# A pause after every indirect transfer instead of after every second one

## The chip, the cores and the metric

The kernel runs on one core of a Trainium2 chip. The metric is the device time of one execution in microseconds (us). Five engines work side by side and meet only at semaphores: TensorE (PE, whose weight loads are listed as PEld), VectorE (DVE), ScalarE (ACT), GpSimd (POOL) and SyncE (SP). SP, ACT and POOL also issue transfers, which the 16 DMA engines carry out.

## The reference

The input is 8 batches of 256 rows of 256 numbers, 2048 rows in all. The whole is two rounds of attention and expert layer, each on layer-normalised rows with the result added to x:

```python
x = x + attn_a(layernorm(x), w_qkv, w_out, q_gain)      # 16 heads of 16, rotary on half of them, causal
x = x + ffn(layernorm(x), ...)
x = x + attn_b(layernorm(x), Wqkv, Wproj, bproj)        # no mask
x = x + ffn(layernorm(x), ...)                          # the same weights
return x

def ffn(x, ...):
    flat = x.reshape(2048, 256)
    logits = flat @ router_w
    _, idx = top_k(logits + router_bias, 4)             # 4 of 64 experts for each row
    score = softmax(logits)[idx]; score = score / score.sum()
    comb = zeros(2048, 64).at[row, idx].set(score)
    g = silu(einsum('nd,edf->nef', flat, wg)); u = einsum('nd,edf->nef', flat, wu)
    routed = einsum('ne,nef,efd->nd', comb, g * u, wd)  # only 4 experts of a row count
    shared = (silu(flat @ swg) * (flat @ swu)) @ swd    # for every row
    return routed + shared
```

## The kernel before, in words

The rows lie in SBUF as 16 tiles of 128 rows (`X`). Each engine has a program of its own, written out by hand in the order in which it works; there are two rounds, `r` = 0 and 1, in every one of them. A round is: projection of queries, keys and values; attention by batch; the router and the shared expert; the experts; and the addition of their results.

Each of the 2048 rows goes to 4 of 64 experts, so there are 8192 pairs of row and expert. DVE works out for each pair a slot (`slot`, by groups of 4 tiles, `place`) in a table in device memory, in which each expert has tiles of 128 slots. Then:

- **Scatter** (line 531 to 540, POOL). For each of 16 tiles and each of the 4 choices `k`, one indirect transfer writes the tile's 128 normalised rows (`xn_all`) to their slots of the table `xd`: 64 transfers in a round. Every fourth tile waits for its slots. In round 0 the last batch is normalised on POOL after 8 of them.
- **Experts.** When all 64 have landed (line 557), POOL loads `xd` in pairs of tiles (`load_rows`), 8 ahead. TensorE turns them (line 924), multiplies them by the experts' weights (lines 941 and 953), ACT and DVE work between, and POOL and ACT store the results to the table `yd`. TensorE has before that the shared expert (`shared_in`, `shared_out`, lines 868 and 877), the last of whose work comes just before the first pair.
- **Gather** (line 573 to 582, POOL). After the last store of `yd` has landed, for each batch 8 indirect transfers read the rows of `yd` by slot into a ring of 16 buffers (`gring`): 64 in a round. From the 17th on, each waits until DVE has used its buffer (`g_used`). DVE multiplies each by its score and adds it to `X` (`combine`, line 1265).
- In round 0 the gather runs beside the projection of round 1: after the 8 additions of a batch DVE takes its statistics, ACT normalises it, TensorE projects it, ACT and DVE split the result in three bf16 parts (lines 983, 1298, 1303), and SP stores them (`store_parts`, line 374, 8 transfers a batch) and loads the stacks of finished batches (line 382). In round 1 the gather is the last stage, and SP stores the rows of a tile pair to `out` as they are done (line 440).

A **pause** (`pause`, line 448) is a memset of an otherwise unused tile of 128x128 on POOL that counts up a semaphore, and a wait of POOL for that count. POOL runs its instructions in order, so whatever stands behind a pause waits for it. The edited loops call it after every second indirect transfer (`k % 2`, `m % 2`): 32 pauses in each of the four stages, 128 in all.

Of the kernel before, what the change touches and what calls it, by code (L numbers as in the profile page):

```python
# [78 lines left out]
def build(nc, t):  # L79
    with ExitStack() as ctx:  # L80
# [363 lines left out]
        def _(pool):  # L444
# [3 lines left out]
            def pause():  # L448

                pauses[0] += 1  # L450
                pool.memset(pause_at[:, :], 0.0).then_inc(paused.sem, 1)  # L451
                pool.wait_ge(paused.sem, pauses[0])

            for r in range(2):
# [37 lines left out]
                def normal_rows(b):  # L492

                    tiles, nth = slice(b * TB, b * TB + TB), (4 if r == 0 else 0) + b + 1
                    pool.wait_ge(*ve_ready(r, nth))
                    pool.tensor_tensor(rstd[:, tiles], ve[:, tiles], mhalf[:, tiles], ALU.pow).then_inc(rstd_ready.sem, 1)
                    pool.wait_ge(*rstd_ready(r, nth))
                    for i in range(b * TB, b * TB + TB):
                        pool.tensor_scalar(xn_all[:, i, :], X[:, i, :], mv[:, i, 0:1], rstd[:, i:i + 1],
                                           ALU.subtract, ALU.mult).then_inc(rp_ready.sem, 1)  # L500
                    pool.wait_ge(*rp_ready(r, b * TB + TB))
# [29 lines left out]
                for i in range(NT):  # L531
                    if r == 0 and i == TB:
                        normal_rows(B - 1)
                    if i % 4 == 0:
                        pool.wait_ge(*slot_ready(r, i // 4 + 1))
                    for k in range(K):
                        pool.indirect_dma_start(xd[:, :], bass.IndirectOffsetOnAxis(ap=slot[:, i, k:k + 1], axis=0),  # L537
                                                xn_all[:, i, :], None).then_inc(scattered.sem, 16)
                        if k % 2:
                            pause()  # L540


                def load_rows(s):
# [29 lines left out]
                for b in range(B):  # L573
                    for m in range(TB * K):
                        n = b * TB * K + m
                        if n >= GRING:
                            pool.wait_ge(*g_used(r, n - GRING + 1))
                        pool.indirect_dma_start(gring[n % GRING], None, yd[:, :],  # L578
                                                bass.IndirectOffsetOnAxis(ap=slot[:, b * TB + m % TB, m // TB:m // TB + 1], axis=0)
                                                ).then_inc(g_in[n % GRING].sem, 16)  # L580
                        if m % 2:
                            pause()

        @block.tensor
        def _(pe):
# [1207 lines left out]
```

## Time and profile before

| | |
|---|---|
| median of 3 runs | 1098.67 us (1094.42 to 1099.07) |
| the profiled execution | 1098.67 us, its span 1097.1 us, mean granted clock of TensorE 0.914 |
| busy: PE, DVE, ACT, POOL | 82%, 64%, 43%, 48% of the span |
| round 0's scatter, first issue to first row load | 249.5 to 344.4 us |
| round 0's experts, to the first gather | 344.4 to 492.8 us |
| round 0's gather | 492.8 to 582.9 us |
| round 1's scatter, first issue to first row load | 766.7 to 859.3 us |
| round 1's experts, to the first gather | 859.3 to 1004.5 us |
| round 1's gather, to the end | 1004.5 to 1097.1 us |

A row of a timeline reads: start in us, duration in us, engine, line, operation, what is written and what is read, and in brackets the idle time of the engine before it with what ended that. "Issue" is idle time in which the engine waited for nothing that the profile shows. The duration of an indirect transfer on POOL is that of its issue; its bytes land later.

### The profile page before, as it was taken

To read this page: it belongs to the slowest core of one execution; us is meant where nothing else is said; L and a number is where in the kernel's file an instruction comes from. 1 tells how busy PE (TensorE), PEld (TensorE's weight loads), DVE (VectorE), ACT (ScalarE), POOL (GpSimd) and SP (SyncE) were. 2 spreads that over 40 slices of the span, in tenths; PEclk is the share of its full clock that TensorE was granted. 3 is DMA by queue.
4 is the path that set the end of the run, shared out by engine and by line. 5 is a ranking of instruction groups with operands and counts; after the bars stand their busy time and mean duration, and the time that the engine had idled before them with its cause. 6 is when DMAs were issued, how large, how long until landed. Compare 5 with 4: busy or idle time off the path is not lost.

```text
span 1097.1 us, 23883 instructions
## 1 busy us (share of the span) xinstructions
PE 898.3 (82%) x7450; PEld 678.7 (62%) x7450; DVE 705.0 (64%) x2262; ACT 466.8 (43%) x978; POOL 522.3 (48%) x703
## 2 busy tenths in 40 slices
PE   6995999998777989996886799998787799998510
PEld 5773666667665877865665355557676677786410
DVE  6888888867941566445655899938882366544533
ACT  3653665651101555643644588852110355562000
POOL 3001254337776333317882343329877633333776
PEclk9997999998999999997888699998898999999855
DMA  8386999909997998843588788407624599873443
GB/s 271 59 159 129 200 246 242 276 3 287 274 248 231 281 278 283 253 133 110 129 183 188 116 117 117 59 1 173 206 92 139 171 299 304 267 241 103 125 117 109
DMA packets 159164, 197.87 MB, mean 180 GB/s; under 512 B 17376, under 2 KB 137696, under 8 KB 155872
## 3 DMA queue, kind: packets, MB, share of 16 engines
q1 hardware_dynamic: 118688, 111.40, 44.4%
q0 software_dynamic: 22848, 68.18, 19.6%
q10 hardware_dynamic: 17504, 16.78, 4.5%
q8 instruction: 60, 0.98, 0.4%
q14 instruction: 64, 0.52, 0.2%
HBM read 132.86 MB, written 90.18 MB: 203 GB/s over the span
## 4 chain that ended last, share of the span: by engine, by line
PE 20%; POOL 12%; DMA 6%; issue 5%; DVE 3%; SPq 3%; ACT 1%; POOLq 0%; DVEq 0%; ACTq 0%
POOL xd L537 6%; PE ps L941 4%; POOL spill L578 3%; PE ps L621 3%; PE ps L724 3%; DMA spill<-yd,slot 3%; PE ps L709 3%; PE ps L953 2%; PE ps L924 2%; POOL tables L578 1%; POOL pause_at L451 1%; PE ps L845 1%; DMA yd<-tmp 1%; SPq L374 1%; PE ps L735 1%
## 5 line engine op out<-in xcount | busy, mean ns | idle before, releaser
L983 ACT ACTIVATE tmp<-ps 128x256 f32<-128x256 f32 (+1 forms) x344 | 156.3, 477 | 93.4 <-PE ps L924 41.3
L1113 ACT ACTIVATE tmp<-ps 128x384 f32<-128x384 f32 (+1 forms) x256 | 135.0, 544 | 60.7 <-PE ps L712 37.4
L537 POOL DMA_INDIRECT xd<-big,slot x128 | 127.2, 994 | 47.8 <-issue 19.5
L489 POOL COPY arena<-negmax 24x2048 bf16<-24x2048 bf16 x32 | 60.5, 1890 | 133.4 <-ACT negmax L983 91.3
L621 PE MATMUL ps<-arena 96*128 96x256 bf16 (+1 forms) x512 | 98.4, 279 | 16.2 <-DVE tmp L1337 7.2
L578 POOL DMA_INDIRECT spill<-yd,slot x96 | 94.9, 989 | 33.1 <-issue 13.1
L709 PE MATMUL ps<-arena 120*128 120x256 bf16 (+1 forms) x512 | 101.2, 265 | 0.5 <-ACT tmp L1113 0.2
L1337 DVE TENSOR_REDUCE tmp<-ps 128x2 f32<-128x512 f32 x128 | 81.8, 684 | 11.5 <-PE ps L621 11.4
L1690 DVE COPY tmp<-ps 128x256 f32<-128x256 f32 x128 | 52.2, 422 | 55.5 <-PE ps L953 29.8
L555 POOL DMA_DIRECT2D yd<-tmp x64 | 25.7, 402 | 122.1 <-DVE tmp L1690 95.0
L1334 DVE CUSTOM_DVE_ANT_0 masked<-ps,hide 128x128 bf16<-128x128 f32 (+1 forms) x256 | 76.2, 352 | 11.8 <-PE ps L621 11.6
L1155 ACT ACTIVATE tmp<-ps 128x512 f32<-128x512 f32 x24 | 14.3, 597 | 161.4 <-PE ps L868 161.4
L1680 DVE SCALAR_TENSOR_TENSOR tmp<-tmp,ps 128x128 f32<-128x128 f32 x128 | 36.7, 286 | 71.0 <-ACT tmp L1191 70.4
L1265 DVE SCALAR_TENSOR_TENSOR X<-spill,comb,X 128x256 f32<-128x256 f32 x96 | 44.8, 483 | 56.7 <-DMA spill<-yd,slot 56.6
L621 PEld LDWEIGHTS ps<-arena 96*128 96x128 bf16 x512 | 38.4, 101 | 68.2 <-issue 24.2
L924 PE MATMUL ps<-ident,big 128*128 128x128 f32 x512 | 72.9, 286 | 9.0 <-issue 6.5
L650 PE MATMUL ps<-xt,weights 128*128 128x256 f32 x256 | 70.2, 435 | 11.1 <-ACT xt L983 10.6
L724 PE MATMUL ps<-tmp 128*32 128x256 f32 (+1 forms) x1024 | 74.8, 365 | 0.1
L877 PE MATMUL ps<-swd,tmp 128*128 128x256 f32 x192 | 53.0, 438 | 23.4 <-DVE X L1648 23.4
L650 PEld LDWEIGHTS ps<-xt,weights 128*128 128x128 f32 x256 | 54.9, 220 | 26.0 <-ACT xt L983 17.1
L924 PEld LDWEIGHTS ps<-ident,big 128*128 128x128 f32 x512 | 56.4, 144 | 21.6 <-issue 17.7
L941 PE MATMUL ps<-tmp,spill 128*64 128x128 f32 x1024 | 67.8, 275 | 1.7 <-DMA spill<-in_we 1.7
(199 smaller groups left out, 1951.0 us busy)
## 6 DMA issues: line engine op xcount, KB each, us to landing
big<-xd POOLq DMA_DIRECT2D x128, 256.0 KB, 4.8
arena<-parts SPq DMA_DIRECT2D x192, 128.0 KB, 5.8
xd<-zero SPq DMA_DIRECT2D x8, 2048.0 KB, 14.3
spill<-in_we SPq DMA_DIRECT2D x128, 128.0 KB, 3.2
yd<-tmp POOLq DMA_DIRECT2D x64, 256.0 KB, 3.6
yd<-tmp ACTq DMA_DIRECT2D x64, 256.0 KB, 3.7
arena<-in_we SPq DMA_DIRECT2D x14, 1024.0 KB, 6.6
yd<-zero SPq DMA_DIRECT2D x8, 1024.0 KB, 23.4
```

The source lines that it names most:

```text
L537: pool.indirect_dma_start(xd[:, :], bass.IndirectOffsetOnAxis(ap=slot[:, i, k:k + 1], axis=0), xn_all[:, i, :], None).then_inc(scattered.s ...
L578: pool.indirect_dma_start(gring[n % GRING], None, yd[:, :], bass.IndirectOffsetOnAxis(ap=slot[:, b * TB + m % TB, m // TB:m // TB + 1], ax ...
L621: mm = pe.matmul(bank[:, at:at + keys], qs[i][0:KR, h, tt * P:(tt + 1) * P], ks[i][0:KR, h, 0:keys], start=True, stop=True)
L650: mm = pe.matmul(ps[1 + side][:, j * S:(j + 1) * S], wqk[r][:, c, col:col + P], xt[:, c, :], start=(c == 0), stop=(c == KC - 1))
L709: mm = pe.matmul(bank[:, kb * S:kb * S + S - q0], ks[i][0:KM, h, kb * P:(kb + 1) * P], qs[i][0:KM, h, q0:S], start=True, stop=not causal(r))
L724: mm = pe.matmul(ps[4][32 * j:32 * j + VW, g % 2 * S + q0:g % 2 * S + S], vb[b % 3][:, kb, h, :], prob[h % 8][:, kb * S:kb * S + S - q0], ...
L924: mm = pe.transpose(ps[s % 2][:, c * 2 * P + tt * P:c * 2 * P + tt * P + P], xpair[s % XRING][:, tt, c * P:(c + 1) * P], ident[:, :])
L941: mm = pe.matmul(ps[2 + j % 2][FF * tt:FF * tt + FF, part * P:(part + 1) * P], w[:, tt, c * 2 * FF + part * FF:c * 2 * FF + part * FF + FF ...
L983: return act.activation(dst, src, ACT.Copy)
L1113: act.activation(prob[h % 8][:, 0:n], ps[2 + h % 2][:, 0:n], ACT.Exp).then_inc(exp_ready.sem, 1)
L1334: ins = dve.tensor_tensor_reduce(masked[:, h % 2, tt * P:tt * P + tt * P + P], bank[:, tt * P:tt * P + tt * P + P], hide[:, P - tt * P:2 * ...
L1337: ins = dve.tensor_reduce(mx[:, 0:TB, h], bank[:, :].rearrange("p (t n) -> p t n", t=TB), AX.X, ALU.max, negate=True)
```

## The change

In both loops the condition on the pause goes, so that POOL pauses after every indirect transfer: 256 pauses where there were 128. Nothing else differs.

```diff
--- before.py
+++ after.py
@@ -536,8 +536,7 @@
                     for k in range(K):
                         pool.indirect_dma_start(xd[:, :], bass.IndirectOffsetOnAxis(ap=slot[:, i, k:k + 1], axis=0),
                                                 xn_all[:, i, :], None).then_inc(scattered.sem, 16)
-                        if k % 2:
-                            pause()
+                        pause()
 
 
                 def load_rows(s):
@@ -578,8 +577,7 @@
                         pool.indirect_dma_start(gring[n % GRING], None, yd[:, :],
                                                 bass.IndirectOffsetOnAxis(ap=slot[:, b * TB + m % TB, m // TB:m // TB + 1], axis=0)
                                                 ).then_inc(g_in[n % GRING].sem, 16)
-                        if m % 2:
-                            pause()
+                        pause()
 
         @block.tensor
         def _(pe):
```

## Rows read from the trace of the kernel before

**Rows 1.** The page, part 4: the chain's shares of the span by engine.
```profile
PE 20%; POOL 12%; DMA 6%; issue 5%; DVE 3%; SPq 3%; ACT 1%; POOLq 0%; DVEq 0%; ACTq 0%
```

**Rows 2.** POOL's scatter issues of round 0 by line: idle before them, times.
```profile
  issue: 9.7, 32
  DVE slot L1556: 8.6, 1
  POOL pause_at L451: 8.3, 30
```

**Rows 3.** The same of round 1's scatter.
```profile
  POOL pause_at L451: 10.1, 31
  issue: 9.8, 32
```

**Rows 4.** Timeline of PE: the first expert matmuls of both rounds.
```profile
347.82 0.63 PE L924 MATMUL ps<-ident,big 128*128 128x128 f32 x4 [3.79 <-issue]
...
862.48 0.63 PE L924 MATMUL ps<-ident,big 128*128 128x128 f32 x4 [2.70 <-issue]
```

**Rows 5.** Timeline of POOL: the first row loads of both rounds.
```profile
344.39 0.78 POOL L546 DMA_DIRECT2D big<-xd  x1 [2.74 <-DMA xd<-big,slot]
...
859.32 0.78 POOL L546 DMA_DIRECT2D big<-xd  x1 [1.92 <-DMA xd<-big,slot]
```

**Rows 6.** POOL's gather issues of round 1 by line: idle before them, times.
```profile
  POOL pause_at L451: 8.4, 31
  issue: 8.2, 27
...
  DVE X L1265: 1.5, 5
```

**Rows 7.** Timeline of POOL and of DVE: the last gather, the last addition.
```profile
1089.37 0.95 POOL L578 DMA_INDIRECT tables<-yd,slot  x1 [0.30 <-issue]
...
1092.24 0.48 DVE L1265 SCALAR_TENSOR_TENSOR X<-tables,comb,X 128x256 f32<-128x256 f32 x1 [0.70 <-DMA tables<-yd,slot]
```

**Rows 8.** The chain in order of time, 560 to 612: start us, us, what.
```profile
569.72 8.39 DMA spill<-yd,slot
...
582.53 1.15 DVE arena L1303
...
600.46 3.74 DMA parts<-tmp
```

**Rows 9.** The pause's memset by line: duration ns min/median/max, first and last start.
```profile
L451 POOL MEMSET pause_at<- x128: 218/219/255, 252.0 to 1090.3; 128x128 f32 x128
```

**Rows 10.** Timeline of POOL in round 0's scatter: start us, us, what, idle before.
```profile
291.19 0.96 POOL L537 DMA_INDIRECT xd<-big,slot  x1 [0.30 <-issue]
...
292.65 0.96 POOL L537 DMA_INDIRECT xd<-big,slot  x1 [0.28 <-POOL pause_at L451]
293.92 0.96 POOL L537 DMA_INDIRECT xd<-big,slot  x1 [0.30 <-issue]
```

**Rows 11.** Landings of round 0's gathers, us from issue.
```profile
DMA to landing us min/median/max: 2.7/3.0/11.1
```

**Rows 12.** Windows: busy us of PE, PEld, DVE, ACT, POOL, granted clock, DMA share.
```profile
345.00:348.00 3.00, 0.18 (x2) 0.21 (x3) 0.00 (x0) 0.00 (x0) 1.75 (x4) 1.00 0.68 184
348.00:350.00 2.00, 1.00 (x7) 0.76 (x6) 0.00 (x0) 0.60 (x1) 1.60 (x3) 0.82 0.86 260
350.00:352.00 2.00, 1.75 (x9) 1.35 (x8) 0.00 (x0) 1.14 (x2) 1.45 (x4) 0.50 0.81 266
```

**Rows 13.** Timeline of POOL and of DVE: a long issue beside a subtraction.
```profile
566.15 1.83 POOL L578 DMA_INDIRECT spill<-yd,slot  x1 [0.27 <-POOL pause_at L451]
...
565.93 1.22 DVE L1303 TENSOR_TENSOR tmp<-tmp 128x1024 bf16<-128x1024 f32 x1
```

**Rows 14.** The page, part 5: the issues by line, busy us, mean ns.
```profile
L537 POOL DMA_INDIRECT xd<-big,slot x128 | 127.2, 994 | 47.8 <-issue 19.5
...
L578 POOL DMA_INDIRECT spill<-yd,slot x96 | 94.9, 989 | 33.1 <-issue 13.1
```

## The prediction

> **What bounds the kernel now.** I read the page first: its chain of work that ended last, then that chain in order of time, then GpSimd's (POOL's) instructions in the four stages that hold the edited loops, then TensorE at the ends of those stages.
>
> The chain gives POOL 12% of the 1097.1 us span, second only to TensorE's 20% [rows 1]. The indirect transfers are issued by POOL in four stages of 64: the scatter of round 0, the gather of round 0, the scatter of round 1, the gather of round 1. The question is in which of them the time between two issues reaches the end.
>
> *Scatter stages.* POOL never waits for data inside them: of the 64 issues of round 0, 32 follow "issue" gaps, 30 follow a pause, and only the first waits for DVE's slots [rows 2]. Round 1 is alike [rows 3]. Behind them TensorE stands idle: 3.79 us before its first expert matmul in round 0, 2.70 us in round 1 [rows 4], because POOL's first load of expert rows is released by the landing of the last scatter [rows 5]. So the last issue sets when the expert stage starts, in both rounds, with no slack.
>
> *Gather of round 1.* Again only pauses and issue gaps between issues [rows 6]; the five that the trace puts down to DVE have the ordinary 0.30 us before them. The last gather starts at 1089.37, and DVE's last addition at 1092.24 follows its landing; after it only the store of the last rows is left [rows 7]. No slack.
>
> *Gather of round 0.* The chain runs through gather 55 of 64 (569.72), which took 8.39 us to land where 3.0 is the stage's median [rows 8, 11], then DVE's last split of a batch (582.53), then SyncE's queue of stores and loads, which begins there and issues without a gap until 600.46, and one landing of 3.74 us. This stage is bound by the gathers up to the 55th and by SyncE's queue behind it.
>
> **The change, part by part.** It removes nothing and moves nothing. It adds a pause after each indirect transfer that had none: 32 in each stage, 128 in all. A pause is a 128x128 memset, 219 ns [rows 9], and a wait for its own increment. Queued behind that wait on POOL is the next indirect transfer, and for that one wait the row loads, or DVE's additions; no other engine waits for the pause itself.
>
> What one pause costs is a difference of two kinds of step that the trace has. Unpaused, transfer to transfer, start to start: 291.19 to 292.65 holds a pause and is 1.46 us; 292.65 to 293.92 holds none and is 1.27 us [rows 10]. So a pause costs some 0.19 us, not its 0.22 us plus a wait, since it takes the place of the 0.30 us gap that an unpaused issue shows. By means of each stage:
> - scatter, round 0: 0.22 + 8.3/30 − 9.7/32 = 0.194 us, x32 = 6.2 us [rows 2, 9]
> - scatter, round 1: 0.22 + 10.1/31 − 9.8/32 = 0.240 us, x32 = 7.7 us [rows 3, 9]. The wait after a pause is longer there, 0.33 us in the mean against 0.28. I don't know whether new pauses meet that too: 6.2 if none does, 7.7 if as many as now. I take 7.0.
> - gather, round 1: 0.22 + 8.4/31 − 8.2/27 = 0.187 us, x32 = 6.0 us [rows 6, 9]
> - gather, round 0: the same 0.19 us, but only the 27 new pauses ahead of gather 55 are on the chain: 5.1 us. The bounds are wide, since that gather's landing was 5.4 us longer than the median. If the shift lets it land beside less traffic, the cost falls to 5.1 − 5.4 = −0.3 us; if it meets the longest landing of the stage, 11.1 us [rows 11], it is 5.1 + 2.7 = 7.8 us. DVE's work (its splits, statistics) is triggered by the same gathers and moves with them, and so do the stores it collides with; so I take 5.1.
>
> Other work in those loops: the normalisation of the last batch in round 0, after 8 scatters, comes 4 x 0.19 = 0.8 us later, which the transposes of it have room for (TensorE doesn't wait for it now; if that cover were gone it would cost 0.8 us, inside the range). The slot numbers are ready before they are asked for, and a slower POOL only adds to that. The weights of the first experts are requested by SyncE in parallel and are earlier, not later, against the rows.
>
> *The clock.* TensorE will be idle 6.2 us longer before the first expert matmul of round 0 and about 7 us longer in round 1. Before: granted clock 1.00 (2.4 GHz) up to 348, 0.82 to 350, 0.50 (1.2 GHz) to 352 [rows 12]. So after 3.79 us of idling there is already a stretch at the lower level. With 10 us of idling the lower level may reach from the first matmul on. The nearest row: TensorE's 2 us at 0.50 held 1.75 us of matmuls, which at the full level is about half, 0.9 us [rows 12]. So from 0 (the row loads, not TensorE, set the pace of those first pairs) to about 1 to 2 us a stage. I take 0. The Trainium skill (TensorE: Matmul & The Clock Gate, What's actually happening) says that an idle TensorE is gated down to 1.2 GHz and starts its next work there; by that the sum would be 1 to 2 us higher in each round, and no row here has an idle stretch of this length at this place.
>
> Sum: 6.2 + 5.1 + 7.0 + 6.0 = 24.3 us. The profiled execution took 1098.67 us, span 1097.1 plus 1.6 around it, and it is also the median of the three runs. 1098.7 + 24.3 = 1123.0 us, 2.2% slower.
>
> **Rivals.**
> - *Round 0's gather is hidden.* SyncE's queue and DVE's backlog, or a kinder landing of gather 55, take up the delay. For it: DVE has several additions in a row near the end of the stage, and the 5.4 us of excess landing. Against: the chain goes through a gather, not through DVE's backlog. Time 1123.0 − 5.1 = 1117.9 us.
> - *More than the sum.* The restart at the lower clock in both rounds (2 to 4 us), or gather 55 landing later (2.7 us). Time 1126 to 1130 us.
> - *No change.* The pauses overlap with something that POOL would have waited for. For it: nothing in the four stages; there POOL's idle time is only pauses and issue gaps. Time 1098.7 us.
> - *Faster: POOL's issues or their landings are now in each other's way.* Spaced wider, each issue would meet fewer of DVE's long instructions and each transfer fewer packets. What there is to win: issues longer than the common 0.96 us (scatter) and 0.95 us (gather), as 1.83 us at 566.15 beside DVE's 1.22 us subtraction at 565.93 [rows 13], come to 127.2 − 128 x 0.96 and 94.9 − 96 x 0.95 [rows 14], 8.0 us over 224 issues, so some 9 us over all 256; and 5.4 us at gather 55 on the chain. With all of these 14.4 us given back the kernel would still be 24.3 − 14.4 = 9.9 us slower, at 1108.6 us. It decides only if over 24.3 + 5.5 = 29.8 us were recovered; then the time would be under 1093.2 us. The Trainium skill (SBUF — State Buffer, SBUF: two separate sides) says that GpSimd can't write the descriptors of its transfers while a DVE instruction holds the port pair that the two share. The trace agrees in the rows quoted, and by that rule the memset itself can be held up likewise, so that a pause wins nothing.
>
> **How the numbers follow.** What a measurement of this kernel can tell from no change is about 0.5%, 5.5 us. Chances: the forecast 0.73 (1119 to 1126), gather of round 0 hidden 0.13 (1116 to 1119), more than the sum 0.10 (1126 to 1130), no change 0.02, faster 0.02. Time: 1123.0 us. The bounds of the sum are 6.2 + 6.2 + 6.0 − 0.3 = 18.1 us (1116.8) and 6.2 + 7.7 + 6.0 + 7.8 = 27.7 us (1126.4), with 2 us of clock 1128.4. Range 1116 to 1128, which leaves out less than 2 in 10, the spread of the runs before (1094.4 to 1099.1) being as wide as it is. Slower 0.96, the same 0.02, faster 0.02.
>
> **What would show each step.** In the changed kernel the memset group has 256 entries at 0.22 us; every step from one indirect transfer to the next is 1.44 to 1.46 us (none of 1.25 to 1.27), so 64 scatters span 97 us instead of 91, and 64 gathers of round 1 span 91 us instead of 85. TensorE's idle time before its first expert matmul is about 10 us in each round, and the expert stages themselves keep their 148.4 and 145.2 us. Wrong, if: a pause beside another pause costs more or less than 0.19 us (a steady step other than 1.45 us); the transfers take another 0.96 us; the landings in round 0's gather change by more than 3 us; or the low-clock stretch after the idling grows the expert stage.

## The result, and the profile after

The changed kernel took 1131.84 us in the median (the undisturbed runs 1128.94 to 1133.81), the kernel before 1096.55 us over its four runs (1093.51 to 1099.07). The ratio is 1.0319, with a 95% interval of 1.0276 to 1.0362: slower by 35 us. (One of the four runs of the changed kernel was disturbed, 1746 us; it is out of the ratio but stands in the median, which without it is 1129.87 us.) Run again later, with more runs of the kernel before beside it, the ratio was 1.0269 (1.0223 to 1.0314), 30 us. The profiled execution took 1126.66 us, span 1125.1 us, 28 us more than that of before.

The page of the changed kernel, the chain's shares by engine and the costliest issues by line:

```profile
PE 20%; POOL 14%; DMA 5%; issue 4%; DVE 3%; SPq 2%; ACT 1%; POOLq 0%; DVEq 0%; ACTq 0%
...
L537 POOL DMA_INDIRECT xd<-big,slot x128 | 128.0, 1000 | 46.9 <-POOL pause_at L451 36.0
...
L577 POOL DMA_INDIRECT spill<-yd,slot x96 | 99.0, 1032 | 33.2 <-POOL pause_at L451 22.8
```

POOL has 14% of the chain where it had 12% [rows 1]. POOL's idle time before its indirect issues, by what ended it: the scatter of round 0, then that of round 1, then the gather of round 1 (us, times), and last the memset's own row (duration ns min/median/max):

```profile
  POOL pause_at L451: 17.2, 62
...
  POOL pause_at L451: 18.8, 62
  issue: 1.1, 1
...
  POOL pause_at L451: 16.8, 62
  DMA yd<-tmp: 2.2, 1
  DVE X L1263: 1.0, 1
...
L451 POOL MEMSET pause_at<- x256: 218/218/248, 253.0 to 1118.3; 128x128 f32 x128
```

The alternation of [rows 2, 3, 6] is gone: "issue" gaps have all but vanished, and 62 waits after a pause stand in their place: 0.28 us each in round 0's scatter, 0.30 in round 1's, 0.27 in the gather. There are 256 memsets of the same 218 ns as in [rows 9]. Two issues in a row of round 0's scatter, as in [rows 10]:

```profile
346.14 0.96 POOL L537 DMA_INDIRECT xd<-big,slot  x1 [0.28 <-POOL pause_at L451]
...
347.61 0.96 POOL L537 DMA_INDIRECT xd<-big,slot  x1 [0.28 <-POOL pause_at L451]
```

Every step is now 1.46 us; the one of 1.27 us is no more. The first row loads on POOL and the first expert matmuls on TensorE, for [rows 5] and [rows 4]:

```profile
352.19 0.78 POOL L545 DMA_DIRECT2D big<-xd  x1 [1.94 <-DMA xd<-big,slot]
...
875.88 0.78 POOL L545 DMA_DIRECT2D big<-xd  x1 [1.92 <-DMA xd<-big,slot]
...
355.24 1.09 PE L922 MATMUL ps<-ident,big 128*128 128x128 f32 x4 [5.84 <-issue]
...
879.12 1.09 PE L922 MATMUL ps<-ident,big 128*128 128x128 f32 x4 [7.47 <-issue]
```

TensorE idles 5.84 and 7.47 us where it idled 3.79 and 2.70; in the second profile of the changed kernel it is 10.77 and 10.18 us. The end of the kernel, for [rows 7]: the last gather and the last addition.

```profile
1117.35 0.95 POOL L577 DMA_INDIRECT tables<-yd,slot  x1 [0.27 <-POOL pause_at L451]
...
1120.24 0.48 DVE L1263 SCALAR_TENSOR_TENSOR X<-tables,comb,X 128x256 f32<-128x256 f32 x1 [0.90 <-DMA tables<-yd,slot]
```

The lengths of the stages, in us, read from the timelines. A stage of indirect transfers is from its first issue to its 64th. The growth is the mean over the kernels of this study that have all pauses of 128 columns in that stage (three, four for the last gather) less the mean over those with the pauses of before in it (three, two for the last gather), so that it doesn't rest on two profiles:

| stage | before | after | after, run again | growth, means | term of the sum |
|---|---|---|---|---|---|
| round 0's scatter | 91.0 | 97.3 | 99.0 | 7.2 | 6.2 |
| round 0's gather | 89.2 | 97.5 | 98.6 | 8.9 | 5.1 on the chain |
| from it to round 1's scatter | 184.7 | 180.3 | 182.3 | −2.2, not settled | (in the 5.1) |
| round 1's scatter | 89.6 | 97.3 | 97.7 | 7.4 | 7.0 |
| round 1's gather | 84.9 | 93.4 | 94.0 | 8.2 | 6.0 |
| expert stage, round 0 | 148.4 | 145.5 | 147.4 | inside its spread | 0 |
| expert stage, round 1 | 145.1 | 148.1 | 148.9 | inside its spread | 0 |

The growths add to 7.2 + 8.9 − 2.2 + 7.4 + 8.2 = 29.5 us. (The interval after round 0's gather is 183.1 to 184.7 us in four kernels with half the pauses or none in that gather, and 180.3 to 182.7 in the three with all of them at 128 columns. But in the kernels below with all pauses at other widths it is 180.2 to 184.5 us, so that a gain there is not shown.)

### The profile page after: what moved, and what is told of

Its sections match the earlier page's. It is cut to its first block and busy times, and to the rows that moved or that the text cites. A ratio compares the mean times of both kernels' runs of the same rounds, so it can differ in the third digit from the quotient of the medians.

```text
span 1125.1 us, 24059 instructions
## 1 busy us (share of the span) xinstructions
PE 906.6 (81%) x7450; PEld 685.9 (61%) x7450; DVE 706.6 (63%) x2262; ACT 465.3 (41%) x978; POOL 554.8 (49%) x831
## 5 line engine op out<-in xcount | busy, mean ns | idle before, releaser
L577 POOL DMA_INDIRECT spill<-yd,slot x96 | 99.0, 1032 | 33.2 <-POOL pause_at L451 22.8
L875 PE MATMUL ps<-swd,tmp 128*128 128x256 f32 x192 | 59.8, 480 | 23.4 <-DVE X L1646 23.4
L922 PEld LDWEIGHTS ps<-ident,big 128*128 128x128 f32 x512 | 57.3, 146 | 27.2 <-issue 24.3
```

The source lines that it names most:

```text
L577: pool.indirect_dma_start(gring[n % GRING], None, yd[:, :], bass.IndirectOffsetOnAxis(ap=slot[:, b * TB + m % TB, m // TB:m // TB + 1], ax ...
L922: mm = pe.transpose(ps[s % 2][:, c * 2 * P + tt * P:c * 2 * P + tt * P + P], xpair[s % XRING][:, tt, c * P:(c + 1) * P], ident[:, :])
```

## The experiments

**Each loop alone.** The first has the changed kernel's scatter and the gather of before, the second the reverse.

```diff
-                        if k % 2:
-                            pause()
+                        pause()
```

> The new pauses in the two scatter stages alone, the gather as before. Theory A (a pause costs the same everywhere; the measured 34.6 us over 128 new pauses are 0.27 us each): +17.3 us, ratio 1.016. Theory B (the step price of 0.19 us holds where DVE adds nothing to X beside the issues; the excess is in the gather, where DVE's additions fall on the start of the issues, since two steps of 1.44 us are as long as the 2.87 us from an issue to its addition): 64 x 0.19 to 0.24 = +12 to +14 us, ratio 1.011 to 1.013, each scatter stage 6.3 to 7.7 us longer, the two gather stages as before (89.2 and 84.9 us from first to last issue).

1115.13 us, ratio 1.0137 (1.0099 to 1.0176), +15.1 us. Scatter stages 98.6 and 97.2 us, gather stages 88.5 and 85.1 us.

```diff
-                        if m % 2:
-                            pause()
+                        pause()
```

> The new pauses in the two gather stages alone, the scatter as before. Theory A (0.27 us for each pause everywhere): +17.3 us, ratio 1.016. Theory B (collisions of DVE's additions with the issues): more than half of the whole, +20 to +22 us, ratio 1.018 to 1.020; runs of issues of 1.1 to 1.2 us instead of 0.95, each with an addition that started up to 0.2 us before it; first to last issue of round 1's gather 93 us or more, where the step price alone gives 90.9.

1116.73 us, ratio 1.0136 (1.0092 to 1.0179), +15.0 us. Scatter stages 91.2 and 90.8 us, gather stages 97.4 and 93.3 us. So the loops cost the same by the clock on the wall, and together they make the 2.7% of the second comparison. The halves are equal, against B, whose 1.018 for the gather lies just above the interval. Their sum is 30 us and not A's 34.6, but A's 1.016 for each is inside both intervals. In the stages the gather did grow more (8.2 and 8.4 us) than the scatter (7.7 and 7.6). Runs of long issues, as B wants, were there: 8 of over 1.0 us in the last gather, where the kernel before has one, its first. Here are three of those of the changed kernel, each with the addition beside it (start, duration, engine, line):

```profile
1029.93 0.48 DVE L1263 SCALAR_TENSOR_TENSOR X<-spill,comb,X 128x256 f32<-128x256 f32 x1 [1.14 <-DMA spill<-yd,slot]
1030.10 1.13 POOL L577 DMA_INDIRECT spill<-yd,slot  x1 [0.27 <-POOL pause_at L451]
...
1031.60 0.48 DVE L1263 SCALAR_TENSOR_TENSOR X<-spill,comb,X 128x256 f32<-128x256 f32 x1 [1.18 <-DMA spill<-yd,slot]
1031.73 1.18 POOL L577 DMA_INDIRECT spill<-yd,slot  x1 [0.27 <-POOL pause_at L451]
...
1033.22 0.48 DVE L1263 SCALAR_TENSOR_TENSOR X<-spill,comb,X 128x256 f32<-128x256 f32 x1 [1.14 <-DMA spill<-yd,slot]
1033.40 1.14 POOL L577 DMA_INDIRECT spill<-yd,slot  x1 [0.27 <-POOL pause_at L451]
```

Each addition starts 0.13 to 0.18 us ahead of an issue, and the issue takes 1.13 to 1.18 us instead of 0.95. Of the next three rows the first two are an addition that began only 0.02 us ahead and its issue, which kept its 0.95 us. The third is the 18th gather, with an idle gap of 0.99 us before it and no cause in the profile but an addition long done:

```profile
1048.60 0.48 DVE L1263 SCALAR_TENSOR_TENSOR X<-tables,comb,X 128x256 f32<-128x256 f32 x1 [0.83 <-DMA tables<-yd,slot]
1048.62 0.95 POOL L577 DMA_INDIRECT spill<-yd,slot  x1 [0.27 <-POOL pause_at L451]
...
1050.77 0.95 POOL L577 DMA_INDIRECT spill<-yd,slot  x1 [0.99 <-DVE X L1263]
```

**A shorter pause.** The memset writes 16 columns in place of 128, in all four stages.

```diff
-                pool.memset(pause_at[:, :], 0.0).then_inc(paused.sem, 1)
+                pool.memset(pause_at[:, 0:16], 0.0).then_inc(paused.sem, 1)
```

(in the changed kernel)

> A pause after every indirect transfer in all four stages, but its memset writes 16 columns instead of 128. Theory A (the excess belongs to the number of pauses, their waits and instructions): the memset falls from 0.22 to about 0.11 us, so 34.6 - 256 x 0.11 = +6.4 us, ratio 1.006, with the spread of the changed kernel and issues of 1.1 to 1.2 us in the gather. Theory B: the step is 0.95 + 0.11 + 0.27 = 1.33 us, a pair 2.66 us, so that an issue starts 0.2 us ahead of the addition as in the kernel before: no long issues in round 1's gather, its 63 steps 84 us. The sum: 256 pauses with 0.11 us less than now, 24.3 - 28.2 = -4 us against the kernel before, ratio 0.996, because the kernel before has 128 pauses of the wide sort.

1107.76 us, ratio 1.0057 (1.0029 to 1.0085), +6.3 us. The memset was 0.126 us, not 0.11, and the step 1.35 us. The last gather was 86.0 us from first to last issue, with no long issue after its first: B's picture of that stage. But the whole came out where A had it (1.006; B's 0.996 is outside the interval). B's sum was wrong: an average step of 1.35 us is that of before, too (1.255 and 1.44), so that nothing was to be won, and the stages came out 3.2, 2.3, 1.4 and 1.0 us above the means of the kernels with the pauses of before, the single gap of 0.7 us among it.

**No pause at all.**

```diff
-                        if k % 2:
-                            pause()
...
-                        if m % 2:
-                            pause()
```

> No pause in any of the four stages. Theory A (0.27 us a pause): 128 pauses less, -34.6 us, ratio 0.968. Theory B (0.19 us a pause, no collisions at a step of 1.255 us, since the addition starts 0.36 us after the next issue but one has started): -24 us, ratio 0.978, every step 1.25 to 1.27 us, first to last issue 80 us in the scatter and 79 us in the gather of round 1. Theory C (the pauses hold something back that then takes longer: the issues' length or their landing grows without them): the issues lengthen over 0.96 us or the landings over 2.8 us, and less than 20 us is won.

1085.79 us, ratio 0.9865 (0.9820 to 0.9909): 14.9 us faster than before, the fastest version of the study. The four stages shrank by 5.8, 5.2, 7.5 and 5.7 us, 24.2 in all: 0.19 us a pause in the mean, 0.16 to 0.23 by stage. Theory C is out: issues and landings in the last gather keep their length. But some 9 us did not reach the end. The first row load of round 0 in this kernel, and TensorE before the expert stage of round 1:

```profile
341.84 0.78 POOL L544 DMA_DIRECT2D big<-xd  x1 [5.65 <-DMA xd<-big,slot]
...
846.12 3.69 PE L873 MATMUL ps<-swd,tmp 128*128 128x256 f32 x16 [2.82 <-DVE X L1644]
849.65 0.60 PE L920 MATMUL ps<-ident,big 128*128 128x128 f32 x4
```

In round 0 the load waited 5.65 us for the landing of the scatter (2.74 in [rows 5]), and 2.7 of the 5.8 us were gone. In round 1 TensorE no longer idles before its first expert matmul: at 849.65 it comes straight from the shared expert, whose last product started at 846.12. The rows were asked for at 844.30. So there it is TensorE's own work that sets the start, where before it had 2.70 us to spare [rows 4]. The rows had landed at 847.41, so that this cost 2.2 us. Round 1's expert stage was 5.6 us longer in all (150.7 us); what the other 3.4 us are is open.

**The changed kernel again.**

> The changed kernel once more, unaltered, against more runs of the kernel before. The two halves alone gave 1.0137 and 1.0136. Theory A (the loops' costs add up and the 3.2% first measured holds too few runs of the kernel before): ratio 1.026 to 1.028, about +29 to +31 us. Theory B (the two loops' pauses make each other worse, as through the lower clock after longer idling): ratio 1.031 to 1.034 again, and the profile shows stages that are longer than in the two halves.

1134.04 us beside a kernel before of 1101.58 us (11 runs), ratio 1.0269 (1.0223 to 1.0314), +29.6 us. Theory A holds: the halves add up, the four stages are within 1.2 us of those of the halves, and B's lowest ratio, 1.031, is at the very edge of the interval. The changed kernel's own time has hardly moved, 1131.8 to 1134.0; it is the kernel before whose medians are 1096.6, 1102.6, 1101.6 and 1099.3 us in the four sets of runs of this study.

**The last stage alone.**

```diff
-                        if m % 2:
+                        if m % 2 or r == 1:
                             pause()
```

> The new pauses in the last stage alone, round 1's gather: 32. By steps alone 6.0 us; by the profiles of the two kernels that have all pauses in this stage, 93.3 and 93.4 us from first to last issue against 84.9: +8.4 us, ratio 1.0077. If only +6 us or less is found (1.0055), the last stage does not pass its length to the end in full. The other three stages and the expert stages keep their lengths within 3 us either way.

1115.23 us, ratio 1.0115 (1.0071 to 1.0159), +12.7 us. The stage itself was 92.2 us, 7.2 longer, with one long issue beside its first. The time is larger than the stage's growth, and the interval (7.8 to 17.5 us) holds the 8.4 that was expected. The profile can't explain the rest: it was taken on the fastest of the six runs, 1106.57 us, 7.9 us above the profile before, and for that one the stage's growth is enough.

This profile shows something else. Its scatter stages are those of the kernel before, yet TensorE did not idle before the experts: 0.0 us in round 0 and 0.20 us in round 1. In round 0 the rows landed at 347.89 us and TensorE took them up at 350.35, since its shared expert had not ended. From 267 to 297 us its granted clock was 0.89, where the kernel before had 1.00; in the two profiles of the changed kernel it was 0.89 and 1.00, and there the idle time was 5.84 and 10.77 us. So the slack of TensorE ahead of the experts differs by some 5 us between executions of the same kernel, and the granted clock before it differs too.

**The width of the pause as a probe.** What did the long issues hang on? If a held issue is one that begins inside an addition, then the length of a step decides, and not in one direction. In the next four kernels only the number of columns of the memset differs, all with a pause after every transfer. The edit is that of the tile for 256, 480 and 160 columns; for 96 the memset writes `pause_at[:, 0:96]`.

```diff
-        pause_at = sb("pause_at", [P, 128])
+        pause_at = sb("pause_at", [P, 256])
```

> A pause after every transfer, memset of 256 columns (about 0.32 us by 0.22 at 128 columns and 0.50 at 480). Theory step price alone: a step of 0.95 + 0.32 + 0.27 = 1.54 us in the gather, 63 steps of round 1's gather 97 us; whole kernel 24 + 256 x 0.10 = +50 us. Theory collision (an addition starts 2.87 us after its gather's issue and runs 0.48 us; an issue that begins inside it is held up to its end): two steps are 3.08 us, which is inside 2.87 to 3.35, so every issue of round 1's gather is held: with d the holding, d = 3.35 + d - 3.08 - 2d, d = 0.13, issues of 1.08 us instead of 0.95, step 1.67 us, 63 steps 105 us. Scatter steps are 1.56 us by either.

1165.18 us, ratio 1.0566 (1.0481 to 1.0651), +62.3 us. The last gather: 102.8 us, 30 long issues of 64. Steps alone gave 97 us, the collision theory 105 with every issue held. Two issues and their additions:

```profile
1080.89 0.48 DVE L1263 SCALAR_TENSOR_TENSOR X<-spill,comb,X 128x256 f32<-128x256 f32 x1 [1.18 <-DMA spill<-yd,slot]
1081.16 1.04 POOL L577 DMA_INDIRECT spill<-yd,slot  x1 [0.27 <-POOL pause_at L451]
...
1082.55 0.48 DVE L1263 SCALAR_TENSOR_TENSOR X<-spill,comb,X 128x256 f32<-128x256 f32 x1 [1.18 <-DMA spill<-yd,slot]
1082.80 1.07 POOL L577 DMA_INDIRECT spill<-yd,slot  x1 [0.27 <-POOL pause_at L451]
```

> A pause after every transfer, memset of 480 columns (0.50 us). Step price alone: a step of 1.72 us, 63 steps of round 1's gather 108.4 us. Theory collision: two steps are 3.44 us, after the end of the addition at 3.35, so nothing is held: issues of 0.95 us again, step 1.72, the same 108.4 us. So the collision theory says that the issues are long at 256 columns and short at 16 and at 480; the rival that a longer pause or more instructions lengthen the issues says that they are longest here. Whole kernel about 24 + 256 x 0.28 = +96 us.

1209.21 us, ratio 1.0965 (1.0895 to 1.1036), +106 us. The last gather: 110.9 us at steps of 1.74 us, 3 long issues. So the issues are long at 256 columns and not at 480, though the pause is longer there: the collision theory's mark. For the two, and for 96 columns, the group of the last gather's issues into one of the two tiles (duration ns min/median/max), in the order 96, 256, 480:

```profile
L577 POOL DMA_INDIRECT tables<-yd,slot x16: 951/952/961, 1042.1 to 1115.1; - x16
...
L577 POOL DMA_INDIRECT tables<-yd,slot x16: 954/1075/1203, 1064.4 to 1147.8; - x16
...
L577 POOL DMA_INDIRECT tables<-yd,slot x16: 952/954/963, 1112.8 to 1202.4; - x16
```

> A pause after every transfer, memset of 96 columns: by 0.126 us at 16, 0.218 at 128 and 0.326 at 256 columns about 0.19 us, 0.03 less than in the changed kernel. Both theories give a step of 1.415 us in the gather, two steps 2.83 us. Collision theory: an issue now starts 0.04 us before the addition that used to come ahead of it (2.87 us), so no issue of round 1's gather is long and its 63 steps take 63 x 1.415 + 0.7 = 90 us (93.2 to 94.0 in the kernels with 128 columns); whole kernel +18 to +22 us, ratio 1.016 to 1.020. Step price alone: the runs of long issues stay as they are, 92 us, ratio 1.021.

1123.13 us, ratio 1.0209 (1.0154 to 1.0264), +23 us. The last gather was 90.0 us, as forecast, with no long issue beside its first. The time is at the step theory's 1.021, but the interval holds both theories' and decides nothing; the stage does.

> A pause after every transfer, memset of 160 columns, about 0.245 us. Two steps are 2.93 us. Collision theory: each issue begins about 0.06 us or more after the start of an addition and is held by about 0.15 us, from the first to the last gather and not only in short runs: most issues of round 1's gather 1.05 to 1.15 us, its 63 steps 63 x (1.465 + 0.15) + 0.7 = 102 us; whole kernel +45 to +50 us, ratio 1.041 to 1.046. Step price alone: 63 x 1.465 + 0.7 = 93 us plus the 1.5 us of the changed kernel's long issues, whole kernel 30 + 256 x 0.027 = +37 us, ratio 1.033.

1146.48 us, ratio 1.0429 (1.0384 to 1.0475), +47 us. The time is what the collision theory gave, but not for its reason: the last gather was 94.3 us with 6 long issues, where a steady run of them and 102 us had been forecast. 39 of its issues began inside an addition, but 34 of these within 0.09 us of its start, and they kept their 0.95 us. I had the threshold wrong. Over the last gathers of seven kernels (before, the changed one twice, 96, 160, 256 and 480 columns) every issue that began 0.10 to 0.35 us after the start of an addition ended 1.30 to 1.33 us after that start, so the earlier the longer: 1.20 us at 0.11, 1.12 at 0.19, 1.04 at 0.27, 0.97 at 0.34. Issues that began within 0.09 us of an addition, or later than 0.36, took 0.95. (A held issue ends 0.83 us after the addition's end, and one alone takes 0.95: an estimate from these is that what has to wait begins some 0.12 us into the issue. Why one right behind the start of an addition isn't held stays open.) And the median from an issue to its addition is 2.94 us and not the 2.87 us of the last one. So two steps must come to some 3.03 us before the collision is steady; at 128 columns they come to 2.88, and only the landings' own spread brings it about, in short runs. The rest of this kernel's profile is a long expert stage in round 1 (153.9 us). Its granted clock was 0.50 from 889 to 900 us, its first 11 us; but the 256-column kernel had 0.50 in its first 9 us, from 899 to 908, and a stage of 148.9 us. So the length is not explained.

## Why the prediction was wrong

It had the direction and the four stages; the size was too small and the range too narrow. It gave +24.3 us and 1123.0 us; the first comparison had +35 us and 1131.84, the second +30. The step that failed is the one from the price of a pause to the price of a stage: the terms held nothing for longer issues and longer waits at the new spacing. Taken apart, the growth of the four stages, 31.6 us in the mean, is 24.3 us of steps, 2.2 us of single gaps and 5.1 us of longer issues.

*Which stages are bound by the issues.* Right for three in these profiles. Both scatter stages pass their length to the expert stage, whose start moved with them, and the end of the kernel moved with the last gather, after which the tail stayed at 7.7 to 7.8 us. The idle time of TensorE that was to show it, about 10 us in each round, was 5.84 and 7.47 us in the profile of the result and 10.77 and 10.18 in the second. "No slack" was too strong: it held for the kernel before as it was profiled, and not where the shared expert ended later, as in the kernel with the last stage alone.

*The price of a pause.* Right as a step: 1.46 for 1.27 us in the scatter, 1.44 for 1.255 in the gather, and −0.19 us in the kernel without pauses. It failed as the price of a stage. The term 6.0 us for round 1's gather measured 8.2 in the mean (7.2 to 9.1): 6.0 of steps, 0.7 of a gap and 1.5 of longer issues. The two last were not in the sum:
- an idle gap of 1.2 us instead of 0.5 ahead of the 18th gather, in both gathers, and one of 1.3 us ahead of the 50th scatter of round 1, 0.7 to 0.8 us each. They stand at the same issue in every kernel that has all pauses in that stage, whatever their width, and in none of the others; each follows a pause that the kernel before lacks. That of round 0's gather and of the last are of one kind with the row at 1050.77 above; this is the scatter's:

```profile
852.30 0.97 POOL L537 DMA_INDIRECT xd<-big,slot  x1 [1.09 <-issue]
```

- the held issues: 9 to 11 long ones in the last gather of the changed kernel's two profiles against one, some 0.2 us each, 1.7 to 2.1 us. (In the kernel with the last stage alone there were two, and its stage grew by 7.2 us.) The spacing of issues changed what they meet. The step of 2.695 us for two kept each issue ahead of the addition; that of 2.88 us doesn't always. The prediction had this contention among its rivals, as something a wider spacing would relieve, and so with the wrong sign. The Trainium skill (SBUF — State Buffer, Who interferes with whom) says that a DVE instruction with two SBUF inputs contends with a GpSimd instruction that reads SBUF, not with one that only writes it, and that whoever comes first keeps the port. The trace agrees: DVE's addition reads the gathered rows and `X`, the indirect issue, which reads its slots, was held, and the memset stayed at 218 to 248 ns throughout.

*Round 1's scatter*, 7.0 us, measured 7.4, and was near by luck: 6.2 us of steps, 0.8 of the gap, 0.4 of longer issues. The bound of 7.7 had the longer wait after a pause spread over the new ones; it belongs to six issues between the 31st and the 45th, which wait 0.52 to 0.56 us in both kernels, and of the new pauses only the one ahead of the 50th has a long wait. *Round 0's scatter*, 6.2 us, measured 7.2 (6.3 in the profile of the result, 8.0 in the other): 6.2 of steps and 1.0 of longer issues.

*Round 0's gather*, 5.1 us on the chain, measured 8.9 us, or 6.7 if the 2.2 behind it were given back. In the profile of the result the chain ran as read, through late landings, DVE's split and SyncE's queue:

```profile
574.01 8.12 DMA spill<-yd,slot
...
582.79 6.58 DMA spill<-yd,slot
...
592.82 1.15 DVE arena L1301
...
610.43 2.85 DMA parts<-tmp
```

The landing of 8.12 us is that of gather 50 and the one of 6.58 us that of gather 56, together 14.7. The kernel before had two on its chain as well, ahead of the 8.39 us [rows 8] one of 7.05 us from gather 49 (at 560.59), together 15.4: the shift won little there. In the second profile the chain took another way: from a landing of 7.91 us of gather 50 through the issues of gathers 56 to 64, the last at 597.43, so that pauses behind gather 55 were on it and SyncE's queue was not. The growth of the stage was larger than the steps by the gap (0.7 us) and by longer issues (2.2 us), like that of round 1.

*The clock.* The lower level was there and longer, as feared: of round 1's restart, in windows of 2 us with busy time of PE, PEld, DVE, ACT and POOL, then the granted clock and the DMA share,

```profile
879.00:881.00 2.00, 1.64 (x7) 1.27 (x8) 0.00 (x0) 0.60 (x1) 1.48 (x3) 0.50 0.84 254
881.00:883.00 2.00, 1.89 (x9) 1.27 (x8) 0.00 (x0) 1.06 (x2) 1.47 (x4) 0.50 0.80 262
883.00:885.00 2.00, 2.00 (x18) 1.67 (x18) 0.00 (x0) 0.73 (x2) 1.34 (x2) 0.50 0.83 272
885.00:887.00 2.00, 2.00 (x22) 1.93 (x20) 0.58 (x2) 0.28 (x1) 0.76 (x3) 0.53 0.77 244
```

that is 8 us at the 1.2 GHz level. Round 1 before had 0.67 from 864 to 866 us and 0.50 from 866 to 868, some 3 us; its round 0 was alike (0.50 from 350 to 352, 0.83 to 354). The expert stages still don't show it: 145.5 and 148.1 us against 148.4 and 145.1, and 144.3 to 153.9 us over all kernels, with no order by the idling before them. At most a few us are in there, which these profiles can't separate.

*The base.* The sum was made on 1098.7 us, and the range took the runs' spread for granted. The kernel before has medians from 1096.6 to 1102.6 us in four sets. The 5 us between +30 and +35 are of that sort; the other 5 us, up to the forecast's 24.3, are the growth that was not in the sum. A forecast as a ratio, 1.022, would have missed 1.0269 by 0.5%.

Shown: that all four stages grow with the pauses (each loop alone, one stage alone, none); the step price in both directions; that issues are held by additions at some spacings. Left open: what makes the one gap at the 18th gather and at the 50th scatter; how much of the expert stages' spread is the clock; why the median with the last stage alone is 12.7 us up, when its fastest run, the profiled one, is explained by the stage; and what beside DVE's additions lengthened the issues of the other three stages, where nothing was varied to find out.

## What to carry to other kernels

Price a change of spacing on the issuing engine with the difference of two steps read from the trace; then ask what the new period meets. Compare a multiple of it with the time from an issue to the work that it releases: where they fall together, two engines can catch each other at every turn. And where the pauses go, the stage gets shorter at once, but only until the next thing is late: of 24 us, a landing in one round took 2.7 and TensorE's shared expert in the other 2.2, and 3.4 more were lost in the expert stage behind it without a cause that the profile shows. Ask too how steady the slack next to a stage is, as one profile shows one value of it.

## What the runs showed of the hardware

An indirect issue on POOL (0.95 us) that began 0.10 to 0.35 us after the start of a DVE addition of 128x256 f32 with both inputs in SBUF (0.48 us) ended 1.30 to 1.33 us after that start; it wasn't lengthened when it began within 0.09 us or after 0.36. A memset on POOL of 128 rows took 126, 192, 218, 245, 326 and 513 ns at 16, 96, 128, 160, 256 and 480 columns. Unpaused indirect issues are 0.30 us apart, and a memset follows one with no gap, so that a pause of 128 columns costs 0.19 us net.
